# Soft mixture of experts: dispatch weights divided by their sums on GpSimd instead of VectorE

**Profiler page.** One profiled execution on the slowest core, in us unless ns is written; L12 is line 12 of the kernel. 1 busy time (PEld: TensorE's weight loads), 2 busy tenths in 40 slices (PEclk: granted clock), 3 DMA queues, 4 the chain that ended last, 5 costly groups with the idle time before them and its releaser, 6 DMA issues.

```text
span 2294.4 us, 39078 instructions
## 1 busy us (share of the span) xinstructions
PE 2051.6 (89%) x15561; PEld 1521.1 (66%) x15561; DVE 1252.2 (55%) x2725; ACT 738.5 (32%) x1481; POOL 507.5 (22%) x739
## 2 busy tenths in 40 slices
PE   7898799968989999986996799989999999998787
PEld 3556688834559999963553366658867776775587
DVE  5565122167784222237667988767724454554586
ACT  3441111134321111123433344222234433332553
POOL 2222200064433100026232332200000000000365
PEclk9998899969998999988998999999999999998799
DMA  2003677411005399931101111573200000000000
GB/s 97 2 2 118 253 287 278 179 48 45 16 8 211 134 327 340 329 126 47 56 2 37 74 74 74 193 300 149 92 1 1 1 1 1 1 20 1 1 18 22
DMA packets 64040, 227.38 MB, mean 99 GB/s; under 512 B 13810, under 2 KB 38898, under 8 KB 48755
## 3 DMA queue, kind: packets, MB, share of 16 engines
q1 hardware_dynamic: 59252, 212.29, 25.7%
q0 software_dynamic: 4608, 12.59, 1.7%
HBM read 183.43 MB, written 41.42 MB: 98 GB/s over the span
## 4 chain that ended last, share of the span: by engine, by line
PE 75%; DVE 11%; issue 5%; POOL 4%; ACT 3%; DMA 2%; SPq 0%; DVEq 0%; POOLq 0%; ACTq 0%
PE bank L1248 14%; PE bank L1262 7%; PE bank L880 5%; PE bank L1835 5%; PE bank L1776 5%; PE bank L457 4%; PE bank L480 4%; PE bank L417 3%; PE bank L138 3%; PE bank L938 3%; PE bank L948 3%; PE bank L873 2%; PE bank L453 2%; PE bank L2231 2%; PE bank L920 1%
## 5 line engine op out<-in xcount | busy, mean ns | idle before, releaser
L1248 PE MATMUL bank<-block_T,expert_w 128*128 128x128 f32 (+1 forms) x2352 | 279.6, 277 | 1.6 <-issue 1.6
L1248 PEld LDWEIGHTS bank<-block_T,expert_w 128*128 128x128 f32 (+1 forms) x2352 | 271.0, 189 | 14.0 <-issue 9.3
L1450 DVE TENSOR_TENSOR hidden<-silu,bank 128x256 f32<-128x256 f32 x202 | 78.5, 389 | 282.9 <-ACT silu L1338 282.7
L155 POOL TENSOR_SCALAR ln_var_eps<-ln_mean_var 128x1 f32<-128x1 f32 x128 | 31.6, 247 | 847.0 <-DVE ln_mean_var L150 846.7
L1338 ACT ACTIVATE silu<-bank 128x256 f32<-128x256 f32 x202 | 72.3, 358 | 403.0 <-PE bank L1248 403.0
L188 DVE SCALAR_TENSOR_TENSOR x_residual<-bank,gates,x_residual 128x256 f32<-128x256 f32 x80 | 38.7, 483 | 225.1 <-PE bank L491 93.3
L1534 POOL DMA_INDIRECT gathered<-sorted_y,pos_int x48 | 48.5, 1011 | 476.0 <-DMA sorted_y<-block_out 464.4
L1262 PE MATMUL bank<-expert_w,hidden 128*128 128x256 f32 (+1 forms) x588 | 141.6, 383 | 0.0
L610 DVE TENSOR_REDUCE row_max<-bank 128x4 bf16<-128x512 f32 x192 | 122.8, 681 | 17.9 <-PE bank L439 17.2
L1723 PE MATMUL bank<-phiT,x_normed_T 128*128 128x512 f32 x256 | 123.0, 625 | 0.0
L138 PE MATMUL bank<-identity,x_normed 128*128 128x128 f32 x256 | 57.1, 311 | 73.2 <-DVE x_normed L163 35.3
(11 more groups left out here) (283 smaller groups left out, 4105.2 us busy)
## 6 DMA issues: line engine op xcount, KB each, us to landing
expert_w<-in_L_experts SPq DMA_DIRECT2D x39, 1536.0 KB, 9.0
expert_w<-in_L_experts SPq DMA_DIRECT2D x23, 2176.0 KB, 8.5
combine_exp_rows<-slot_logits SPq DMA_DIRECT2D x16, 1024.0 KB, 3.8
expert_w<-in_expert_w SPq DMA_DIRECT2D x11, 1024.0 KB, 7.2
dispatch<-combine_exp_rows SPq DMA_DIRECT2D x10, 1024.0 KB, 5.4
block_rows<-sorted_x SPq DMA_DIRECT2D x62, 128.0 KB, 8.5
sorted_y<-block_out SPq DMA_DIRECT2D x62, 128.0 KB, 8.7
slot_logits<-combine_exp_rows SPq DMA_DIRECT2D x6, 1024.0 KB, 4.8
```

The lines of the kernel that those rows point to most:

```text
L1248: mm = t.matmul(c.banks[o][0:m, at:at + P], w[:, col:col + m], x_in[:, k, :], start=k == 0, stop=k == KD - 1)
L1450: v.tensor_tensor(self.hid[s % 2][0:m, gr[0]:gr[0] + len(gr), :], self.silu[number % 2][0:m, 0:size].rearrange("p (c t) -> p c t", t=P), c ...
```

**Starting point.**

| | us |
|---|---|
| median of 3 runs | 2296.79 (2296.03 to 2297.73) |
| the profiled execution, its own time | 2295.61 |
| span of its profile | 2294.4 |

**Task.**

```python
def _L2_ffn_ref(x, phi_w, phi_b, expert_w, expert_b):
    T, Z, D_DIM = (8, 512, 256)
    N_EXP, P_SLOT, H = (64, 32, 256)
    ...
    logits = (jnp.einsum('tzd,ed->tze', x, phi_w) + phi_b).reshape(t, z, n, p)
    D = jax.nn.softmax(logits, axis=3)
    C = jax.nn.softmax(logits, axis=2)
    X_tilde = jnp.einsum('tznp,tzd->npd', D, x)
    X_tilde = jnp.clip(X_tilde, -33000.0, 65000.0)
    mu = jnp.mean(X_tilde, axis=-1, keepdims=True)
    var = jnp.mean(jnp.square(X_tilde - mu), axis=-1, keepdims=True)
    X_tilde = (X_tilde - mu) * jax.lax.rsqrt(var + LN_EPS)
    X_tilde = jnp.tanh(X_tilde)
    Y_tilde = jnp.einsum('npd,ndH->npH', X_tilde, expert_w) + expert_b[:, None, :]
    Y = jnp.einsum('tznp,npH->tzH', C, Y_tilde)
    return Y
```

**Change tried.** VectorE keeps the sums and the reciprocals, and writes the reciprocals to one of two new buffers. The product of the whole tile, 128 x 2048, is one instruction on GpSimd, behind the subtraction of the slot maxima of the same tile. TensorE's row sums wait for GpSimd's product (`disp_made`). VectorE waits, before it makes the sums of tile b, for the product of tile b - 2, which read the same buffer.

```diff
@@ -1676,6 +1676,7 @@
         self.gmax, self.gsum = t("expert_max", [P, NEXP], BF16), t("expert_sum", [P, NEXP])
+        self.ginv = [t("one_over_expert_sum", [P, NEXP]) for _ in range(2)]
@@ -1697,7 +1698,7 @@
-        self.disp_made = sig("dispatch_weights")
+        self.inverted, self.disp_made = sig("one_over_dispatch_sums"), sig("dispatch_weights")
@@ -1920,11 +1921,11 @@
         v.wait_ge(*self.disp_exped.at(4 * b + 2 * h + 2))
+        if b >= 2 and h == 0:
+            v.wait_ge(*self.disp_made.at(b - 1))
         v.tensor_reduce(sums, part, AX.X, ALU.add).then_inc(*c.vstep.up())
         v.wait_ge(*c.vstep.now())
-        v.reciprocal(sums, sums).then_inc(*c.vstep.up())
-        v.wait_ge(*c.vstep.now())
-        v.tensor_tensor(part, part, sums[:, :, None].to_broadcast([P, n, PSLOT]), ALU.mult).then_inc(*(self.disp_made if h else c.vstep).up())
+        v.reciprocal(self.ginv[b % 2][:, h * n:(h + 1) * n], sums).then_inc(*self.inverted.up())
@@ -2026,6 +2027,9 @@
             m = by_expert(self.lg[b % self.nl])
             g.tensor_tensor(m, m, spread(self.smax), ALU.subtract).then_inc(*self.less_slot.up())
+            g.wait_ge(*self.inverted.at(2 * b + 2))
+            m = by_expert(self.disp[b % self.nd])
+            g.tensor_tensor(m, m, self.ginv[b % 2][:, :, None].to_broadcast([P, NEXP, PSLOT]), ALU.mult).then_inc(*self.disp_made.up())
```

**After the run.** The edit saved 1.2% of the run time.

The kernel with the change takes 2268.57 us (2268.14 to 2270.66) beside 2296.41 us of the kernel before on the same chip: ratio 0.988, 95% interval 0.9863 to 0.9897, so it is 27.8 us faster. The spans of the two profiled executions, 2294.4 and 2266.9 us, differ by 27.5 us.

The account below looks back on a forecast made before the run. VectorE was taken to limit the first four steps, TensorE the loop from the fifth on. Terms: 17 + 3 + 2.5 + 4.4 - 2.2 = 24.7 us off 2296.8; predicted 2273 us, between 2266 and 2282.

Parts of the forecast that it names:

- Early steps: First four tile-loop steps, without row sums: both products leave VectorE, a step goes from 15.2 to 9.5 us, 17 us in three.
- The first row sums: End of the fourth step: row sums wait for GpSimd's product of tile 3, starting after 9.3 us, not 12.2; 3 us gained.
- The fifth step: Fifth tile-loop step, 17.5 us long with a last collision: falls to TensorE's pace of about 15 us, 2.5 us gained.
- Late steps: Ten later steps, TensorE nearly always busy: each gives back its 0.44 us wait for VectorE, 4.4 us in all.
- Behind the last tile: After the last tile: one 4.5 us GpSimd product replaces a 1.22 us half, so TensorE waits 2.2 us longer.
- The rival: GpSimd's product takes twice 4.5 us beside VectorE's reductions; steps with row sums grow 2 us each, 2305 us; chance of slower 0.03.

**Why the prediction was right, and where its steps were off.**

The prediction was 2273 us, between 2266 and 2282; the kernel takes 2268.6 us, 27.8 us less than before. The main cause is a limit on VectorE that only the first steps of the 16-tile loop have: there it no longer makes the two products of a tile, one of which also waited for GpSimd, and the three early steps alone give 17.9 of the 27.5 us between the two profiled executions. With the product moved for the first four tiles alone the kernel was 23.4 us faster, with it moved for the last twelve alone 6.0 us; that is a little more than the whole together, as either takes away a collision in the fifth step.

**Early steps: VectorE is the limit, and one of the two products waits for GpSimd.** Said: 15.2 to 9.5 us a step, 17 us in three. It was 15.2 to 9.25 us, 17.9 us in three. Two causes stand behind it. With GpSimd's subtraction of the slot maxima cut down to one expert of 64 in the old kernel, and both products left on VectorE, the product of 4.2 us fell to 1.22 us and three steps from 45.7 to 34.6 us: 11.1 us are the collision and what hung on it. The other 6.9 us are the two products' own time, 1.14 us each from start to next start. The collision can be read off the old timeline: the long product began at 1251.00 and took 4.17 us; GpSimd's instruction ended at 1249.58 + 4.50 = 1254.08, and 1254.08 + 1.22 is 1255.30, near the product's end of 1255.17. VectorE's reductions to the expert sums, which read one tile, took 1.20 to 1.25 us beside GpSimd's instructions and without them. The Trainium skill, page "SBUF — State Buffer", section "Who interferes with whom", says that a VectorE instruction with two inputs in SBUF contends with a GpSimd instruction that reads SBUF, that the pair of ports which the two share is an exclusive lock and the order of issue decides who blocks, and that reductions on trn2 do not contend. All three agree with this case: 4.17 against 1.22 us for the product, which began after GpSimd's instruction, while that one took its 4.50 us; and the reduction is as long either way.

**The first row sums wait for GpSimd.** Said: they begin 3 us sooner. It was 3.6 us, as the product took 3.65 us and not 4.2 to 4.5. But the prediction stopped there and left out what came with the wait: behind 2.38 us of idle TensorE the 16 matmuls took 5.38 us in place of 3.62, at a mean granted clock of 0.67, which gave 1.8 us back. With GpSimd's product cut down to one expert of 64 they had no idle time ahead and took 3.62 us.

**The fifth step** was to give 2.5 us, as its collision (a product of 3.52 us) goes and TensorE's pace is left, and gave 2.9.

**Late steps: TensorE is the limit.** Said: 0.44 us a step, 4.4 in ten. It was 0.61 us, 6.1 in ten. The step at fault was to take the idle time in the row for the cost of the wait. Ends of matmuls are modelled in the profile, and the row's 1.88 us for four matmuls overlap with the next start by 0.17 us when nothing waits. The start-to-start distances, 2.32 against 1.71 us, had the whole price. That the product would be ready in time was right: TensorE was busy for 147.00 of 147 us.

**Behind the last tile.** Said: 2.2 us lost. The row sums there began 1.1 us later after the expert sums, behind a wait of 4.12 us in place of 2.97; the product was again 3.64 us where 4.5 was reckoned. From there to the end another 0.4 us was lost.

**The rival** was a GpSimd product of twice the length beside VectorE's reductions, and 2305 us. It did not happen: 3.64 us on average over 16 products, and GpSimd's subtraction kept its 4.52 us. With the product cut down to one expert of 64, three early steps took 27.63 us against 27.75 and ten late ones 146.37 against 146.37, so VectorE was not slowed either.

The terms summed to 24.7 us off, which is 2272.1 us, and the forecast was put at 2273; the spans differ by 27.5. The gain was larger than said by 0.9 us in the early steps, 0.6 ahead of the first row sums, 0.4 in the fifth step, 1.7 in the late ones and 1.1 behind the last tile; smaller by the 1.8 us of the lower clock and by 0.4 at the end; 0.2 us lie ahead of the loop. The mechanism held, but the misses partly cancel, and that is luck: 4.7 us of gain too little against 2.2 us of cost left out. The largest two are the clock, a term that was not there at all, and the late steps. Differences of a few us between two kernels can be noise: in the profiled executions of the four cut-down or partly changed kernels the first slot maximum began 1.3 to 4.0 us later than before, ahead of everything that was edited.

**What to carry to other kernels.**

Find the steps of a pipelined loop whose limit differs from the rest (here the first four, which have no row sums), and cost a change there first. A VectorE instruction with two SBUF inputs whose row is long only beside a GpSimd instruction, and ends one usual duration after it (here 1.22 us), is probably waiting for it; cutting the GpSimd instruction down shows it. Moving such an instruction to GpSimd took away its own time and the wait here, and the price was paid only where a consumer stood waiting for the moved result. Read the price of a TensorE wait from the starts of its instructions, not from the idle time of the row, and look for a lower clock behind it.

**What the runs showed of the hardware.**

- GpSimd's product of 128 x 2048 with one factor repeated along the innermost axis took 3.64 us; its subtraction of the same size, with a factor repeated along the outer axis, took 4.52 us. Both have two SBUF inputs. The runs do not tell whether it is the access pattern or the operation. The Trainium skill, page "GPSIMD Engine Reference", section "Elementwise — side-by-side cycle accounting", measures 4497 ns for a `tensor_tensor` add of 2048 fp32 elements. The subtraction agrees; the product, at 3.64 us, is below it, and for it the measured time holds.
- The granted clock fell to 0.50 of full, the 1.2 GHz level, in the row sums behind the last tile, which began at 1444.27 after an idle time of 4.12 us. Three single microseconds of it (the 0.50 stands between GpSimd's busy time and the DMA share), at the full clock, at half and at the full clock again:

```profile
1444.00:1445.00 1.00, 0.73 (x4) 0.69 (x5) 0.00 (x0) 0.00 (x0) 0.12 (x1) 1.00 0.89 180
...
1446.00:1447.00 1.00, 1.00 (x4) 0.74 (x3) 0.00 (x0) 0.00 (x0) 0.00 (x0) 0.50 1.08 246
...
1449.00:1450.00 1.00, 1.00 (x7) 0.87 (x6) 0.31 (x1) 0.00 (x0) 0.00 (x0) 1.00 0.97 197
```

- An idle time does not always bring the fall. Behind the last tile the 48 matmuls of the row sums took 12.29 us after 2.97 us of idle time in the kernel before, and 12.28 in that kernel with GpSimd's subtraction cut down, but 10.60 us after the same 2.97 us with the product moved for the first four tiles alone, at a granted clock of 1.00 throughout, and 10.60 us after 0.72 us with GpSimd's product cut down to one expert. After 4.12 us they took 12.29 us with the whole change and 13.04 with the product moved for the last twelve tiles alone. What decides between these is left open; it is worth 1.7 to 2.4 us here. Single runs spread more than that: with GpSimd's subtraction cut down they took 2277.0 to 2283.4 us.
